# Decoder layer on one core: the inputs of the next batch moved into the tail of this one, eight FFN slices beside them

## The chip, the cores and the metric

The kernel runs on one core of a Trainium2 chip. The metric is the device time of one execution in microseconds (us). Five engines run their own instruction streams and meet at semaphores: PE (TensorE, matmuls), DVE (VectorE), ACT (ScalarE), POOL (GpSimd) and SP (SyncE, which here only issues transfers).

## The reference, cut to what matters

Four batches of 512 rows of 512 channels; one decoder layer, each of three parts followed by a layer norm of the sum:

```python
x = layernorm(x + attn(x, Wq, Wk, Wv, Wp))      # 16 heads of 32; ternary weights
x = layernorm(x + wkv(w, u, k=x, v=ctx))        # a scan over time for every channel
x = layernorm(x + ffn(x))                       # silu(x Wg) * (x Wu), then Wd; 1408 wide
```

In attn every linear layer quantises its input rows to 8 bits by their own maximum, and so are q, k, v (by row and head), the softmax weights, the output y (by row and head) and the projected y. wkv is a recurrence with a decay and a bonus for the present step, a quotient of two such sums.

## The kernel before, in words

Rows are handled in tiles of 128 (NT = 4 a batch), channels in chunks of 128 (NC = 4), heads in pairs (PT = 8 a tile, PB = 32 "pairs" p a batch). Weights stay in SBUF. Each engine's program is one fixed order written by hand; a loop over batches b calls on each engine the same three stages.

- attention_inputs(b). scale_x (line 855): row maxima of x, the scales xs; gx, the maximum over a partition's rows, goes to POOL, where L350 (PARTITION_ALL_REDUCE) makes gx_all of it. round_x (L496, ACT) makes integers on a grid, SP transposes them (turn_x, L259), PE multiplies by the Q, K and V weights (project_x, L673), DVE takes maxima by head and scales (scale_qkv, L891 to L905, and quantise_qkv, L912), ACT copies q twice and the high halves of k and v (split_qkv, L503, L509), POOL makes their low halves (kv_low, L362), SP transposes q and k (turn_qk, L267, L269). Beside them go the first six FFN slices (INPUT_SLICES) of batch b - 1.
- An FFN slice k: PE's gate and up products (L788), Silu on ACT (L615), the product with up on DVE (L1124, signals hidden_ready), its high half on ACT (L621), its low half on POOL (L448, hidden_pair_ready). The next slice's gate waits for silu_done, its up for hidden_ready, its DVE step for hidden_pair_ready. There are NI = 11 a batch. Then four down products (L801), 22 matmuls each.
- attention(b). For each pair p: two score matmuls (L684), two row maxima (L918), two biases on POOL (L370), two exps on ACT (L537), one transposing transfer of the weights on SP (L277), 16 small matmuls on PE (L700) LAGS (4, 4, 6, 6) pairs later. Scores have three buffers (DEEP), so the scores of pair p wait for the exps of pair p - 3. After a tile's eight pairs, project() runs it through rescaling, transposing (turn_y, L284), the output projection (L742) and the x1 sum (L1013), in numbered steps spread over the following pairs; step 15 is the high and low halves of y on ACT and POOL, 18 the projection, 20 its rounding, 23 the sum. Of tiles 2 and 3 this comes behind the last pair: the tail. There measure_x1 and normalise_x1 finish x1, PE transposes it (turn_x1, L749), and the slices 6 to 10 of batch b - 1 run.
- wkv(b). ACT takes e = exp (L578); DVE scans (denominator, L1032; numerator, L1040); POOL weighs e with v (L403) and checks the reciprocal (L407); ACT takes Ln and Exp of it (L582, L585); divide and complete (L1049, L1056) leave wkv in vT. PE's down products of batch b - 1 stand ahead of the transposes back (turn_wkv, L759). add_wkv, measure_x2 and normalise_x2 make x2, split and transposed to x2T (L593, L412, L291); the results of batch b - 1 are normalised beside it (third_measure, third_root, third_normalise) and stored. round_x(b + 1, 0) and its Q, K, V product are issued here already.

After batch 3 its own FFN follows alone: 11 slices and four down products. POOL also reduces gu once, between the inputs and the attention of batch 0 (L346). SP fetches the next x once x1 is done (L324), and the next vT after wkv's transposes, behind turn_x2 (L332).

The order around the change is that of the functions below.

## Time and profile before

| | us |
|---|---|
| median of three runs | 933.25 (929.31 to 934.45) |
| the profiled execution | 929.62 |
| its span, first to last instruction | 927.8 |
| busy in it: DVE, PE, ACT, POOL | 627.0, 549.6, 392.5, 290.1 |
| mean granted clock of PE, share of full | 0.724 |

A line of a timeline has start and length in us, engine, line of the kernel, operation, what it writes and reads, how many instructions are merged (x), and in brackets the idle time before it with what ended it; "issue" there means that the profile shows nothing that the engine waited for. Times are from the span's start.

### The profile page before, as it was taken

What the parts mean: (1) busy time and instruction counts of PE and PEld (TensorE: products, weight loads), DVE (VectorE), ACT (ScalarE), POOL (GpSimd) and SP (SyncE); (2) the same over time, 40 slices, a digit from 0 to 9 for tenths busy, and PEclk for the clock granted to TensorE, in tenths of its full rate; (3) what the DMA queues carried; (4) which work ended last, traced back from release to release, by engine and by line L of the source; (5) the groups of instructions that cost most, each with busy time, mean ns of one, the idle gap of its engine ahead of it and who ended that gap; (6) DMA issues with size and microseconds to landing.
All of it is one profiled execution on the core that took longest, in us unless ns stands there. A gap on an engine that the chain in (4) does not pass through costs nothing.

```text
span 927.8 us, 11026 instructions
## 1 busy us (share of the span) xinstructions
PE 549.6 (59%) x3816; PEld 247.8 (27%) x3816; DVE 627.0 (68%) x1195; ACT 392.5 (42%) x792; POOL 290.1 (31%) x468
## 2 busy tenths in 40 slices
PE   0624653215856557674857557854766556952987
PEld 0202222111313233331313233321323222421433
DVE  6775775696958655797958754796967764696114
ACT  3226762212458652502458651412448661421320
POOL 0122231422433212433433312534242232524222
PEclk9855565557975568977975557977885567975999
DMA  5525863575338660105329660105229671003001
GB/s 193 147 57 90 139 112 60 116 127 108 69 60 152 114 103 12 46 23 130 64 55 155 119 105 11 46 23 131 54 45 158 114 115 23 0 12 79 1 0 46
DMA packets 223352, 74.54 MB, mean 80 GB/s; under 512 B 212544, under 2 KB 213952, under 8 KB 223296
## 3 DMA queue, kind: packets, MB, share of 16 engines
q1 hardware_dynamic: 218512, 65.32, 37.4%
q0 software_dynamic: 2480, 4.33, 2.5%
q10 hardware_dynamic: 2304, 4.20, 1.2%
q8 instruction: 30, 0.49, 0.2%
q14 instruction: 26, 0.21, 0.1%
HBM read 21.51 MB, written 4.19 MB: 28 GB/s over the span
## 4 chain that ended last, share of the span: by engine, by line
DVE 44%; PE 23%; DMA 11%; issue 8%; ACT 7%; POOL 6%; SPq 0%; DVEq 0%; POOLq 0%; ACTq 0%
PE score_bank L788 10%; DVE neg_max L918 8%; PE y_bank L742 6%; DMA arena<-arena 5%; ACT wide L537 4%; DMA weightT<-wide 3%; DVE wide L901 3%; DVE raw_max L891 3%; DVE rows L1032 3%; PE score_bank L673 2%; DVE wide L1040 2%; PE score_bank L801 2%; DVE rows L1034 2%; POOL arena L394 2%; DMA x2T<-arena 2%
## 5 line engine op out<-in xcount | busy, mean ns | idle before, releaser
L537 ACT ACTIVATE wide<-score_bank,exp_bias,sc 128x512 f16<-128x512 f32 x256 | 195.7, 782 | 78.2 <-POOL exp_bias L370 76.2
L918 DVE TENSOR_REDUCE neg_max<-score_bank 128x1 f32<-128x512 f32 x256 | 161.6, 679 | 28.0 <-PE score_bank L684 27.0
L370 POOL TENSOR_SCALAR exp_bias<-neg_max,sc 128x1 f32<-128x1 f32 x256 | 68.6, 268 | 187.2 <-DVE neg_max L918 174.9
L700 PE MATMUL y_bank<-v_pair,weightT 128*128 128x32 f16 x2048 | 75.2, 187 | 62.1 <-DMA weightT<-wide 44.1
L684 PE MATMUL score_bank<-kT,qT 64*128 64x512 f16 x256 | 82.8, 544 | 43.4 <-ACT wide L537 36.0
L788 PE MATMUL score_bank<-x2T,gT 128*128 128x512 f16 x352 | 93.4, 413 | 22.7 <-issue 22.7
L801 PE MATMUL score_bank<-dT,hT 128*128 128x512 f16 x352 | 87.6, 415 | 31.3 <-DVE o_tile L1133 21.7
L742 PE MATMUL y_bank<-ternT,arena 128*128 128x512 f16 x128 | 56.3, 620 | 70.3 <-DMA arena<-arena 70.3
L673 PE MATMUL score_bank<-ternT,rows 128*128 128x512 f16 x192 | 61.2, 476 | 61.5 <-DVE wide L901 28.5
L788 PE MATMUL score_bank<-x2T,uT 128*128 128x512 f16 x352 | 89.8, 402 | 11.5 <-DVE o_tile L1124 11.4
L700 PEld LDWEIGHTS y_bank<-v_pair,weightT 128*128 128x128 f16 x2048 | 63.8, 103 | 109.8 <-DMA weightT<-wide 75.2
L448 POOL TENSOR_TENSOR hT<-o_tile,hT 128x512 f16<-128x512 f32 x44 | 51.3, 1165 | 133.4 <-ACT hT L621 133.4
L1124 DVE SCALAR_TENSOR_TENSOR o_tile<-score_bank,us_n,o_tile 128x512 f32<-128x512 f32 x44 | 32.9, 747 | 87.4 <-PE score_bank L788 46.5
L615 ACT ACTIVATE o_tile<-score_bank,gs_n 128x512 f32<-128x512 f32 x44 | 30.1, 685 | 102.8 <-PE score_bank L788 102.8
L398 POOL TENSOR_TENSOR rstd<-var_eps,minus_half 128x1 f32<-128x1 f32 x48 | 31.6, 662 | 90.1 <-DVE var_eps L1020 89.5
L801 PEld LDWEIGHTS score_bank<-dT,hT 128*128 128x128 f16 x352 | 36.4, 105 | 81.7 <-DVE o_tile L1133 23.2
L593 ACT CAST arena<-x_rows 128x512 f16<-128x512 f32 x16 | 9.7, 614 | 110.4 <-DVE x_rows L1026 93.6
L788 PEld LDWEIGHTS score_bank<-x2T,gT 128*128 128x128 f16 x352 | 36.6, 105 | 71.4 <-issue 39.7
L362 POOL TENSOR_TENSOR k_pair<-arena,k_pair 128x512 f16<-128x512 f32 x16 | 18.5, 1155 | 114.6 <-ACT v_pair L509 114.6
L537 ACT ACTIVATION_READ_ACCUMULATOR wide<-score_bank,exp_bias,sc 128x1 f32 x256 | 53.0, 207 | 0.0
L788 PEld LDWEIGHTS score_bank<-x2T,uT 128*128 128x128 f16 x352 | 34.8, 102 | 60.7 <-DVE o_tile L1124 17.9
L503 ACT COPY arena<-wide 128x1024 f16<-128x1024 f16 x16 | 16.7, 1045 | 75.9 <-DVE wide L901 75.9
(122 smaller groups left out, 845.5 us busy)
## 6 DMA issues: line engine op xcount, KB each, us to landing
x_in<-x SPq DMA_DIRECT2D x4, 1024.0 KB, 5.4
arena<-wT SPq DMA_DIRECT2D x4, 1024.0 KB, 8.9
vT<-ctxT SPq DMA_DIRECT2D x4, 1024.0 KB, 6.1
out<-o_tile ACTq DMA_DIRECT2D x16, 256.0 KB, 2.0
weightT<-wide SPq DMA_TRANSPOSE x128, 3.3
gT<-gateT POOLq DMA_DIRECT2D x1, 1408.0 KB, 13.1
uT<-upT POOLq DMA_DIRECT2D x1, 1408.0 KB, 18.7
dT<-downT POOLq DMA_DIRECT2D x1, 1408.0 KB, 25.0
```

Source lines behind the costliest of these rows:

```text
L370: g.tensor_scalar(exp_bias[:, p % 4, half:half + 1], neg_max[:, p % 4, half:half + 1], sc[:, at:at + 1], LOG_GRID, ALU.mult, ALU.add).then ...
L398: g.tensor_tensor(rstd[which][:, t % 2, :], var_eps[which][:, t % 2, :], minus_half[:], ALU.pow).then_inc(rstd_ready[which], 1)
L448: g.tensor_tensor(hT[:, k, 1, :], hidden, hT[:, k, 0, :], ALU.subtract).then_inc(hidden_pair_ready, 1)
L537: a.activation(w_int[:, g % RING, half * T:(half + 1) * T], score_bank[:, 2 * (p % DEEP) + half, :], ACT.Exp, bias=exp_bias[:, p % 4, half ...
L673: last = te.matmul(score_bank[:, w + t % 2, :], xT[:, t % 2, c, :], ternT[:, w, c, :], start=(c == 0), stop=(c == NC - 1))
L684: te.matmul(score_bank[:, 2 * (p % DEEP) + half, :], qT[at, j, t * P:(t + 1) * P], kT[at, j, :], start=True, stop=True).then_inc(scores_do ...
L700: last = te.matmul(y_bank[:, t % 2, head * HD:(head + 1) * HD], weightT[:, g % WRING, half * NT + c, :], v_pair[:, c, head, part, :], star ...
L742: last = te.matmul(product_bank(t), yT_pair[:, i, :], ternT[:, 3, i % NC, :], start=(i == 0), stop=(i == 2 * NC - 1))
L788: last = te.matmul(bank, weights[:, i % NC, k * P:(k + 1) * P], x2T[:, i, :], start=(i == 0), stop=(i == 2 * NC - 1))
L801: last = te.matmul((FG, FU)[t % 2], hT[:, i, part, t * P:(t + 1) * P], dT[:, i, :], start=(i == 0 and part == 0), stop=(i == NI - 1 and pa ...
L918: v.tensor_reduce(neg_max[:, p % 4, half:half + 1], score_bank[:, 2 * (p % DEEP) + half, :], AX.X, ALU.max, negate=True).then_inc(max_done, 1)
L1124: v.scalar_tensor_tensor(out=hidden, in0=FU, scalar=us_n[:, k:k + 1], in1=silu, op0=ALU.mult, op1=ALU.mult).then_inc(hidden_ready, 1)
```

## The change

attention_inputs(b) is no longer a stage. For batch 0 the inputs run ahead of the loop. For the others they are spread:

- x of batch b + 1 is fetched by SP at the start of attention(b) into x_next (a part of arena) and again, as residual, into x1_rows in wkv(b), between turn_x2(1) and turn_x2(2); x_in is gone. The next vT is fetched ahead of turn_x2(0).
- In attention(b): the row maxima on DVE at pairs 16 to 19, xs and gx at 21, the norm steps (input_scales) at 24; reduce_gx(b + 1) on POOL behind the biases of pair 22; round_x of tiles 0 and 1 on ACT at 25 and 28, their transposes on SP at 28 and 31; the products of tile 0 on PE at step 34.
- between(b), the tail, holds the rest of the inputs of b + 1 and slices 0 to 7 of batch b - 1 (BETWEEN_SLICES = 8). turn_x1 comes behind them, for all tiles at once.
- wkv(b) holds slices 8 to 10 among the scans, and the down products as before.
- PE starts attention(b + 1) behind turn_wkv, once e_ready and down_read allow it. x2_rows and c_value are doubled, grid has its own place in wide, WRING is 6 for 7.

Cut to its core. What the new functions replace stands in the functions printed above; renamed buffers are left out:

```diff
-WRING = 7
+WRING = 6
...
-INPUT_SLICES = NT + 2
+BETWEEN_SLICES = 8
...
+        x_next = arena[:, 0:NT, :]
...
+            def attention(b):
+                if b + 1 < B:
+                    if b:
+                        sp.wait_ge(wkv_chunk_ready, b * NC)
+                    else:
+                        sp.wait_ge(weight_ternary, NW)
+                    sp.dma_start(x_next, xd[:, (b + 1) * NT:(b + 2) * NT, :]).then_inc(x_loaded, 16)
                 for p in range(PB):
                     turn_weights(b, p)
                     for t in range(2):
                         if since(t, p) == 15:
                             turn_y(b, t)
+                    if b + 1 < B and p in (28, 31):
+                        turn_x(b + 1, (p - 28) // 3)
+
+            def between(b):
+                n = b + 1
                 turn_y(b, 2)
+                if n < B:
+                    turn_x(n, 2)
+                    turn_q(n, 0)
+                    turn_k(n, 0)
                 turn_y(b, 3)
-                    sp.dma_start(x_in[:], xd[:, (b + 1) * NT:(b + 2) * NT, :]).then_inc(x_loaded, 16)
+                if n < B:
+                    turn_x(n, 3)
+                    for t in range(1, NT):
+                        turn_q(n, t)
+                        turn_k(n, t)
+
+            def wkv(b):
+                n = b + 1
+                if n < B:
+                    sp.wait_ge(wkvT_done, n * NT)
+                    sp.dma_start(vT[:], cd[:, n * NC:(n + 1) * NC, :]).then_inc(ctx_loaded, 16)
                 turn_x2(b, 0)
+                turn_x2(b, 1)
+                if n < B:
+                    sp.wait_ge(x2_summed, n * NT)
+                    sp.dma_start(x1_rows[:], xd[:, n * NT:(n + 1) * NT, :]).then_inc(residual_loaded, 16)
+                turn_x2(b, 2)
+                turn_x2(b, 3)
...
+                        first_root(b, 0)
+                    if p == 22 and b + 1 < B:
+                        reduce_gx(b + 1)
+
+            def between(b):
                 project(b, 2, 15)
+                kv_low(b + 1, 0)
                 project(b, 3, 15)
+                ffn_slice(b - 1, 0)
+                first_root(b, 1)
+                kv_low(b + 1, 1)
+                ffn_slice(b - 1, 1)
+                first_root(b, 2)
+                kv_low(b + 1, 2)
+                ffn_slice(b - 1, 2)
+                ffn_slice(b - 1, 3)
+                first_root(b, 3)
+                ffn_slice(b - 1, 4)
+                kv_low(b + 1, 3)
+                for k in range(5, BETWEEN_SLICES):
+                    ffn_slice(b - 1, k)
...
+                weigh(b, 0)
+                weigh(b, 1)
+                weigh(b, 2)
+                ffn_slice(b - 1, 8)
+                weigh(b, 3)
+                ffn_slice(b - 1, 9)
+                ffn_slice(b - 1, 10)
                 for c in range(NC):
+                    check_denominator(b, c)
                 third_root(b - 1, 0)
                 third_root(b - 1, 1)
                 second_root(b, 0)
                 second_root(b, 1)
+                add_residual(b - 1, 2)
                 x2_low(b, 0)
                 x2_low(b, 1)
                 second_root(b, 2)
                 second_root(b, 3)
+                add_residual(b - 1, 3)
                 third_root(b - 1, 2)
                 x2_low(b, 2)
+                x2_low(b, 3)
                 third_root(b - 1, 3)
...
+                if b and t == 0:
+                    act.wait_ge(pair_weighed, b * PB)
+                if b >= 2 and t < 2:
+                    act.wait_ge(x2T_in[t], landed((b - 1) * NT - 2 + t))
...
+                    if p in (25, 28):
+                        round_x(b + 1, (p - 25) // 3)
+
+            def between(b):
+                n = b + 1
                 project(b, 2, 15)
+                round_x(n, 2)
+                split_qkv(n, 0)
+                project(b, 3, 15)
+                silu_gate(b - 1, 0)
                 project(b, 2, 20)
+                hidden_high(b - 1, 0)
+                round_x(n, 3)
+                silu_gate(b - 1, 1)
+                split_qkv(n, 1)
+                hidden_high(b - 1, 1)
+                silu_gate(b - 1, 2)
+                split_qkv(n, 2)
+                hidden_high(b - 1, 2)
+                silu_gate(b - 1, 3)
                 project(b, 3, 20)
+                hidden_high(b - 1, 3)
+                silu_gate(b - 1, 4)
+                hidden_high(b - 1, 4)
+                split_qkv(n, 3)
+                for k in range(5, BETWEEN_SLICES):
+                    silu_gate(b - 1, k)
+                    hidden_high(b - 1, k)
...
+                for k in range(BETWEEN_SLICES, NI):
+                    silu_gate(b - 1, k)
+                    hidden_high(b - 1, k)
...
+            def inputs(b, t):
+                if b == B:
+                    return
+                if t == 0:
+                    order = (Q, K, V)
+                else:
+                    order = (V, Q, K) if t % 2 else (Q, K, V)
+                for i, w in enumerate(order):
+                    if t and i == 1:
+                        pe.wait_ge(scaled_done, b * NT + t)
+                    last = project_x(b, t, w)
+                last.then_inc(qkv_done, 1)
...
+                    if p == PB + 2:
+                        pe.wait_ge(exp_done, 2 * (b + 1) * PB)
+                        inputs(b + 1, 0)
                     for t in range(3):
                         project(b, t, since(t, p))
+
+            def between(b):
+                n = b + 1
+                ffn_slice(b - 1, 0)
+                inputs(n, 1)
+                ffn_slice(b - 1, 1)
                 project(b, 3, 18)
+                inputs(n, 2)
+                ffn_slice(b - 1, 2)
+                ffn_slice(b - 1, 3)
+                inputs(n, 3)
+                for k in range(4, BETWEEN_SLICES):
+                    ffn_slice(b - 1, k)
+                pe.wait_ge(x1_ready, n * NT)
+                if n < B:
+                    pe.wait_ge(scaled_done, (n + 1) * NT)
+                for c in range(NC):
+                    turn_x1(b, c)
...
+                for k in range(BETWEEN_SLICES, NI + NT):
...
+            def next_x(b, p):
+                if b == B:
+                    return
+                if p in (16, 17, 18, 19):
+                    t = p - 16
+                    dve.wait_ge(x_loaded, (b + 1) * 16)
+                    chain.step(v.tensor_reduce(xm[:, t:t + 1], x_next[:, t, :], AX.X, ALU.max, apply_absolute_value=True))
+                if p == 21:
+                    chain.wait()
+                    finish_scale_x(slice(0, NT))
+                    largest_x()
+                if p == 24:
+                    input_scales(b)
...
+                    next_x(b + 1, p)
                     if p == 26:
                         measure_x1(b, 0)
                     if p == 29:
                         normalise_x1(b, 0)
+
+            def between(b):
+                n = b + 1
                 for step in (14, 14.5, 15):
                     project(b, 2, step)
+                scale_qkv(n, 0)
+                quantise_qkv(n, 0)
                 for step in (9, 10, 12, 12.5, 13, 13.5, 14, 14.5, 15):
                     project(b, 3, step)
                 for step in (19, 19.5, 20, 20.5):
                     project(b, 2, step)
+                ffn_slice(b - 1, 0)
                 measure_x1(b, 1)
                 project(b, 2, 23)
+                scale_qkv(n, 1)
+                quantise_qkv(n, 1)
                 normalise_x1(b, 1)
+                ffn_slice(b - 1, 1)
                 measure_x1(b, 2)
+                scale_qkv(n, 2)
+                quantise_qkv(n, 2)
+                ffn_slice(b - 1, 2)
+                for step in (19, 19.5, 20, 20.5):
+                    project(b, 3, step)
                 normalise_x1(b, 2)
+                ffn_slice(b - 1, 3)
+                project(b, 3, 23)
                 measure_x1(b, 3)
+                ffn_slice(b - 1, 4)
+                scale_qkv(n, 3)
                 normalise_x1(b, 3)
+                quantise_qkv(n, 3)
+                for k in range(5, BETWEEN_SLICES):
+                    ffn_slice(b - 1, k)
...
+                denominator(b, 0)
+                denominator(b, 1)
+                ffn_slice(b - 1, 8)
+                denominator(b, 2)
+                denominator(b, 3)
+                ffn_slice(b - 1, 9)
                 numerator(b, 0)
                 numerator(b, 1)
+                ffn_slice(b - 1, 10)
                 numerator(b, 2)
                 numerator(b, 3)
                 divide(b, 0)
                 divide(b, 1)
                 complete(b, 0)
                 complete(b, 1)
+                scale_down(b - 1, 0)
                 divide(b, 2)
+                add_residual(b - 1, 0)
                 divide(b, 3)
+                complete(b, 2)
+                complete(b, 3)
+                third_measure(b - 1, 0)
+                scale_down(b - 1, 1)
+                add_residual(b - 1, 1)
+                third_normalise(b - 1, 0)
                 third_measure(b - 1, 1)
                 add_wkv(b, 0)
                 add_wkv(b, 1)
+                third_normalise(b - 1, 1)
                 measure_x2(b, 0)
                 measure_x2(b, 1)
                 add_wkv(b, 2)
+                scale_down(b - 1, 2)
                 normalise_x2(b, 0)
                 normalise_x2(b, 1)
+                add_wkv(b, 3)
                 measure_x2(b, 2)
                 measure_x2(b, 3)
+                scale_down(b - 1, 3)
                 third_measure(b - 1, 2)
```

## Rows read from the trace of the kernel before

**Rows 1.** The page: busy us of the engines over the span

```profile
PE 549.6 (59%) x3816; PEld 247.8 (27%) x3816; DVE 627.0 (68%) x1195; ACT 392.5 (42%) x792; POOL 290.1 (31%) x468
```

**Rows 2.** Windows by stage: start:end, length, busy us of each engine, clock, DMA, GB/s

```profile
76.39:144.46 68.07, 41.04 (x538) 20.05 (x538) 49.85 (x112) 52.30 (x132) 19.81 (x66) 0.58 0.80 127
144.46:174.85 30.39, 11.39 (x79) 6.58 (x80) 14.23 (x43) 2.59 (x6) 5.53 (x7) 0.61 0.16 30
...
204.00:270.72 66.72, 44.35 (x166) 18.76 (x166) 48.07 (x85) 23.26 (x34) 24.19 (x27) 0.81 0.36 71
270.72:339.20 68.48, 40.84 (x538) 20.08 (x538) 50.32 (x114) 52.42 (x132) 19.01 (x63) 0.57 0.75 123
339.20:379.50 40.30, 28.26 (x161) 13.40 (x162) 17.45 (x43) 11.40 (x17) 10.19 (x10) 0.81 0.18 39
379.50:412.70 33.20, 22.12 (x88) 9.12 (x89) 31.56 (x40) 9.68 (x14) 14.49 (x10) 0.85 0.07 27
412.70:481.62 68.92, 44.64 (x166) 18.64 (x166) 53.18 (x96) 23.47 (x34) 27.91 (x31) 0.80 0.37 80
```

**Rows 3.** Timeline, inputs of batch 1: start, us, engine, line, what

```profile
226.83 1.76 DVE L891 TENSOR_REDUCE raw_max<-score_bank 128x48 f32<-128x1536 f32 x1
...
232.02 1.23 DVE L912 TENSOR_TENSOR arena<-wide,kv_step 128x1024 f32<-128x1024 f16 x1
...
250.79 1.76 DVE L891 TENSOR_REDUCE raw_max<-score_bank 128x48 f32<-128x1536 f32 x1 [0.43 <-PE score_bank L673]
```

**Rows 4.** Timeline of POOL around its all-reduces, and DVE's values for them

```profile
11.51 0.38 POOL L350 PARTITION_ALL_REDUCE gx_all<-gx  x1 [9.79 <-issue]
...
69.02 0.38 POOL L346 PARTITION_ALL_REDUCE gu_all<-gu_max  x1 [6.03 <-DVE gu_max L845]
76.11 2.02 POOL L370 TENSOR_SCALAR exp_bias<-neg_max,sc 128x1 f32<-128x1 f32 x6 [6.71 <-issue]
...
225.54 0.38 POOL L350 PARTITION_ALL_REDUCE gx_all<-gx  x1 [6.18 <-issue]
234.51 1.16 POOL L362 TENSOR_TENSOR k_pair<-arena,k_pair 128x512 f16<-128x512 f32 x1 [8.59 <-ACT v_pair L509]
...
217.25 0.15 DVE L864 TENSOR_REDUCE gx<-xm 128x1 f32<-128x4 f32 x1
...
68.20 3.68 DVE L918 TENSOR_REDUCE neg_max<-score_bank 128x1 f32<-128x512 f32 x6
```

**Rows 5.** Timeline, attention 1: first weights to reach PE; then batch 2's first input products

```profile
277.19 0.51 PEld L700 LDWEIGHTS y_bank<-v_pair,weightT 128*128 128x128 f16 x16 [3.17 <-DMA weightT<-wide]
...
425.51 4.94 PE L673 MATMUL score_bank<-ternT,rows 128*128 128x512 f16 x12 [9.04 <-DMA rows<-rows]
```

**Rows 6.** The page's DMA issues: size, median us to landing

```profile
x_in<-x SPq DMA_DIRECT2D x4, 1024.0 KB, 5.4
...
vT<-ctxT SPq DMA_DIRECT2D x4, 1024.0 KB, 6.1
```

**Rows 7.** Timeline of ACT: table load and first exps of the scan

```profile
378.20 1.28 ACT L578 ACT_TABLE_LOAD   x1
379.50 2.42 ACT L578 ACTIVATE arena<-score_bank,e_shift 128x512 f32<-128x512 f32 x4
```

**Rows 8.** Timeline, last FFN: hidden of its first and last slice, down products

```profile
861.47 0.75 DVE L1124 SCALAR_TENSOR_TENSOR o_tile<-score_bank,us_n,o_tile 128x512 f32<-128x512 f32 x1 [9.75 <-PE score_bank L788]
...
897.34 0.75 DVE L1124 SCALAR_TENSOR_TENSOR o_tile<-score_bank,us_n,o_tile 128x512 f32<-128x512 f32 x1 [2.70 <-POOL hT L448]
...
900.02 20.85 PE L801 MATMUL score_bank<-dT,hT 128*128 128x512 f16 x88 [3.42 <-POOL hT L448]
```

**Rows 9.** Timeline, second numerator and down products of the scan, last third_normalise

```profile
394.87 1.40 DVE L1042 SCALAR_TENSOR_TENSOR arena<-arena,now_gain,wide 128x511 f32<-128x511 f32 x1
...
396.92 12.49 PE L801 MATMUL score_bank<-dT,hT 128*128 128x512 f16 x44 [7.78 <-DVE o_tile L1133]
...
427.18 0.55 DVE L1026 TENSOR_SCALAR o_tile<-o_tile,mean_var,rstd 128x512 f32<-128x512 f32 x1 [0.86 <-POOL rstd L398]
```

288 lines of the change are left out of this document (103 added, 185 removed).

## The prediction

> **What bounds the kernel now.** Read the page's head first [rows 1]: DVE is the busiest engine at 627.0 us of 927.8 (68%), PE 59%. No engine is full, so the question is which stages run beside one another. The windows by stage [rows 2] answer it for the second batch, 270.72 to 481.62: attention from first to last exp takes 68.48 us, with ACT busy for 52.4; the tail (last two projections, x1, five FFN slices) 40.30, with DVE busy for only 17.45; the scan 33.20, with DVE busy for 31.56; then x2, the inputs and six slices, 68.92 until the next first exp, with DVE busy for 53. The tail has room on every engine, the scan has none on DVE. The inputs stand alone with slices; their pitch is 8.0 us a tile (226.83 to 250.79, three tiles [rows 3]), a DVE chain.
>
> The other thing to see is POOL around its all-reduce [rows 4]. The reduction is 0.38 us long. Before one, POOL sits 6.18 us for "issue" (219.36 to 225.54), the gx values being there since 217.40. For gu it sits 6.03, though gu_max, named as releaser, came last, just ahead of DVE's maxima of 68.20. And after it the bias, whose maximum was there before 69.0, starts only at 76.11, again 6.71 of "issue". I read this as POOL changing its code before the reduction and back after it, so a reduction holds POOL for 6.2 + 0.4 + 6.7 = 13.3 us. Before, for batches 1 to 3, both lie where POOL has nothing else to do: 8.6 us idle till k_pair. The GPSIMD Engine Reference (Instruction dispatch) of the Trainium skill has the first call to a freshly loaded kernel pay some 6 us of code load; by that, counted once for a reduction, the sum below would be three times 6.7 us lower. The row of the bias says that the way back is paid too, and the sum goes by it.
>
> **The change part by part.** The sum is made against the profiled execution, 929.62 us (its span 927.8).
>
> A, attentions 0 to 2. reduce_gx moves behind pair_bias(22). POOL's queue then holds the bias of pair 23, and behind it the exps, the weights and PE's next scores. 13.3 us instead of a pair's pitch of 2.1 (68.48 / 32) is 11.2 late. ACT idles 16 of its 68 us, so it could catch up; but bias 24 stands on POOL behind project(1, 15) and the scores of pair 26 on PE before project(1, 18), and both follow from exp 23. Attention 0, whose first three pairs had their maxima ready before the first exp, takes 68.07 all the same [rows 2]. I take 10.0. Bounds: 4 (one switch, less the pitch), 17 (each switch 9.8, POOL's longest idle for issue, beside the weight loads at the start [rows 4]). ACT gets two round_x of 128x512, an ACTIVATE like the scan's exps, 0.6 each [rows 7]: 1.2 more. The four maxima, xs and norm steps on DVE (about 5 us) fall in its 18 idle us, or in the stall: nothing; without that cover up to 5. WRING 6 for 7 leaves PE's lag as it was: nothing. A = 3 x 11.2 = +33.6.
>
> B, start of attentions 1 and 2. SP now issues the next x (1 MB, 5.4 us to landing [rows 6]) ahead of the first weight transposes. PE waits 3.2 us for the first of these now, with the scores of pair 5 behind it [rows 5]. I take +3 each, of 0 to 6: B = +6. In batch 0 the load lies in the wait for the gu switch. The residual fetch and the earlier vT load go past turn_x2 on SP's queue; they are in C and D.
>
> C, from batch 0 to 1. Tail now 30.39 with DVE busy for 14.23 [rows 2]. It gets four tiles of 6.4 us of DVE work (226.83 to 233.25 [rows 3]) = 25.6, behind 12 matmuls of PE that start with the last exp (4.94 [rows 5], 5.2 with the wait), and 0.6 of ACT: 45.6, +15.2. The 66.72 from wkv's transposes to the next first exp shrink to x2 alone: DVE's work for x2 is 15.0 in D, some 10.4 without the third norm of a batch before; ACT's last two copies wait some 3.6 longer for transposes that now stand behind the 1 MB of vT (6.1 [rows 6]); 1.2 for maximum and bias. 15.2, so -51.5. C = -36.3.
>
> D, twice, batches 1 to 2 and 2 to 3. The merged stage: DVE 17.45 of now + 3 slices of 0.75 + 25.6 = 45.3, and 2.4 where POOL's low halves slow the small steps (8.0 a tile less a slice [rows 3]). Waits: 5.2 PE at the head; 1.4 the Silu table, which is loaded in ACT's idle time now and then behind y_high (1.28 a load [rows 7]); 2.0 slice 3 waits for POOL, which does kv_low(2) before low half 2; 1.3 slice 4 behind inputs 3 on PE; 1.9 slice 5, whose Silu is queued behind split_qkv(3) on ACT; 5.5 slices 6 and 7 alone (3.6 a slice in the last FFN, 861.47 to 897.34 for ten [rows 8], less 0.75); 2.5 PE at 1.2 GHz after its idle (12.49 for 44 down matmuls [rows 9] against 10.4, half of the last FFN's 88); 1.9 last copy and Exp table. Together 69.4 for 40.3: +29.1. Nothing bounds the waits singly; together they lie between what DVE and PE's head leave, 55 (R2), and the parts end to end, 83 (R3); I keep to the queues' written order, which is nearest to how the inputs run now. SP: turn_y(3) is now behind turn_x(2), turn_q(0) and turn_k(0). turn_k waits for kv_low(0), some 15 us after the last exp, y_pair(3) comes at 17 or 18: nothing, and what kv_low is late beyond that, the projection is too. The two turn_x stand among the last weight transposes, where SP waits for exps: nothing.
> The scan: slices 8 to 10 go into DVE's order. The second numerator ends at +16 us now (394.87 + 1.40 against 379.50 [rows 7, 9]); with three slices and POOL's contention the last hidden is there at +19.5, its low half at +21.4. Only then may the down products start, 88 matmuls in 20.85 [rows 8], and turn_wkv stands behind them on PE. 42.5 for 33.2: +9.3. The chunks themselves are ready at +33, so what is late next is PE. On ACT, Ln and the reciprocals wait for Silu 10. There is one table load more in the scan; a load is 1.28 us and the next ACTIVATE follows 0.02 later [rows 7]. ScalarE: Activation LUTs (What ACT_TABLE_LOAD costs) of the Trainium skill puts a switch at 2.66 us with its drain; by that the two newly exposed loads would add 2.8 us to each batch that has slices. The row shows no drain, so the sum has 1.28.
> From turn_wkv to the next first exp: DVE's x2 work as now, 15.0 (412.70 to 427.73 [rows 9]); third_root(3) is now behind x2_low(3), whose transposes wait for vT: 2.6; maximum and bias 1.3: 18.9 for 68.9: -50.0. D = 2 x (29.1 + 9.3 - 50.0) = -23.2.
>
> E, batch 3. Its tail takes eight slices for five and no inputs: three more at the 3.6 of the last FFN, 10.8, less some 5.8, since y_high(3) and the low half of y no longer stand behind a slice on ACT and POOL, and PE no longer stops at turn_x1 between slices: +5.0. An end of 0 or of 10.8 is in the range. The scan +9.3. The last FFN stays. E = +14.3.
>
> Sum: 33.6 + 6.0 - 36.3 - 23.2 + 14.3 = -5.6, so 924.0 on the profiled execution. I put the median at 927 (3 us above, as the median 933.25 is 3.6 above 929.62).
>
> **The rivals.**
> R1, the way back is free or covered: A falls by 6.7 three times, 904. It is also what one code load by the skill's rule above would give. For it: only one reduction of five shows the way back, batch 0's, where PE and DMA had just begun. Against: there is nothing else that the bias waited for. 0.13.
> R2, the merged stage is bound by work alone: the waits after slice 3 overlap, 55 us for 69.4: 29 less, 895. For: DVE would be 87% busy, less than in the scan (95%). Against: every slice goes round PE, ACT, DVE, ACT, POOL in order. 0.11.
> R3, slower: the inputs don't run inside the tail, as the change says; the engines' fixed orders lay the parts end to end. Then the merged stage is 40.3 + 4 x 8.0 + 3 x 3.6 = 83, and 62 in batch 0: 44 more in all, 968. Half of the overlap lost is 946, which I take. It decides from a quarter lost (10.3 us, to 934.3). For: five orders written by hand, ACT's with some twenty steps that alternate between q, k, v, Silu and hidden. Against: PE has the K and Q products ready well ahead. 0.22.
> R4, each switch is 9.8 us under the transposes' traffic (DMA share 0.75 in attention [rows 2]), not 6.5: 3 x 6.6, 944. For: the idle at the start. Against: part of that idle is the wait for gx, as DVE's first x maxima wait for x and the weights land until then. 0.10.
>
> **How the numbers follow.** The forecast has 0.44: 927 with a range of its own of 912 to 940. My measurement bound is 0.5%, 4.65 us, what runs of this kernel can tell from no change. Of the 0.44, 0.20 is faster by more, 0.17 within, 0.07 slower. R1 and R2 are faster (0.24), R3 and R4 slower (0.32), but for 0.01 of R3 within. Faster 0.44, same 0.18, slower 0.38. The range 896 to 958 reaches from near R2 over R4 and half of R3; outside lies the worse half of R3 and a part of R2, under 0.2.
>
> **What would show it.** Right: in attentions 0 to 2 one idle time of ACT near 10 us, ended by a bias behind the all-reduce, with 6 us of "issue" on POOL on both sides; none in attention 3; last exp to first e of the scan at 46, 69, 69 and 45 us; e to turn_wkv at 29, then 42 to 43, with PE and not DVE last; turn_wkv to the next exp at 15 to 19 us. Wrong: an attention as short as now (R1), a merged stage under 60 (R2) or over 76 (R3), a switch over 8 us (R4).

## The result, and the profile after

The changed kernel takes 929.66 us in the median of 14 runs, the kernel before 932.69 beside it: a ratio of 0.9961, 95% interval 0.9942 to 0.9980. That is inside the forecast's range (896 to 958), 2.7 us above its 927. Of the sides it fell on "same", within 0.5%, near its edge; the forecast had given that 0.18 and faster 0.44. The profiled execution has 929.77 us (span 928.0) against 929.62 before, so the tables below explain a difference of 0.15 us. It is no quiet change: some 154 us were taken out in one place and given back in three others.

The page's busy times first, which answer to [rows 1]:

```profile
PE 534.5 (58%) x3816; PEld 241.8 (26%) x3816; DVE 631.2 (68%) x1192; ACT 389.1 (42%) x789; POOL 292.5 (32%) x468
```

No engine does much more or less than before. What moved shows in the windows by stage, cut at the same events as [rows 2] (first exp, last exp, first e of the scan, turn_wkv, next first exp); the columns are those of [rows 2]:

```profile
77.83:157.23 79.40, 41.63 (x538) 20.05 (x538) 53.81 (x128) 53.40 (x134) 20.17 (x67) 0.56 0.66 109
157.23:205.84 48.61, 23.86 (x123) 10.89 (x124) 41.06 (x83) 12.66 (x20) 11.36 (x11) 0.71 0.39 65
205.84:236.75 30.91, 1.42 (x8) 1.02 (x6) 29.77 (x24) 9.67 (x15) 17.63 (x13) 0.56 0.85 153
236.75:251.30 14.55, 5.01 (x22) 3.27 (x22) 11.90 (x26) 2.38 (x5) 7.07 (x10) 0.62 0.57 157
251.30:336.01 84.71, 41.69 (x538) 20.01 (x538) 53.65 (x128) 53.71 (x134) 20.15 (x67) 0.54 0.70 124
336.01:405.80 69.79, 54.99 (x262) 24.37 (x263) 45.84 (x87) 25.13 (x37) 22.66 (x21) 0.85 0.27 51
405.80:448.95 43.15, 31.37 (x132) 13.03 (x131) 36.37 (x38) 14.35 (x21) 18.38 (x13) 0.92 0.02 6
448.95:467.14 18.19, 3.76 (x23) 1.97 (x21) 14.86 (x33) 2.48 (x5) 11.37 (x13) 0.61 0.76 195
...
681.89:749.48 67.59, 42.10 (x538) 20.07 (x538) 52.06 (x117) 52.35 (x132) 19.74 (x66) 0.55 0.81 136
749.48:794.33 44.85, 38.02 (x214) 18.38 (x215) 19.62 (x47) 15.48 (x23) 13.53 (x13) 0.88 0.12 24
794.33:837.77 43.44, 31.67 (x133) 13.19 (x132) 36.37 (x38) 14.36 (x21) 18.38 (x13) 0.92 0.02 6
```

Read the merged stage of the second batch: 69.79 us with PE busy for 55 and DVE for 46, where the tail before had 40.30 with DVE busy for 17. And after turn_wkv only 18.19 us are left to the next first exp, where 68.92 were. Stage by stage, after less before, in us:

| | forecast | measured |
|---|---|---|
| attention 0 | +11.2 | +11.4 |
| attentions 1, 2 | +14.2 each | +16.3, +16.1 |
| attention 3 | 0 | -1.9 |
| batch 0: merged, scan, to next exp | +15.2, 0, -51.5 | +18.1, +1.8, -52.2 |
| batch 1: merged, scan, to next exp | +29.1, +9.3, -50.0 | +29.4, +10.0, -50.7 |
| batch 2: the same | +29.1, +9.3, -50.0 | +28.8, +10.0, -51.1 |
| batch 3: merged, scan | +5.0, +9.3 | +4.3, +10.2 |
| start, end | 0, 0 | +1.4, -1.6 |
| sum | -5.6 | +0.2 |

The first loss, in the timeline of attention 1 (POOL, ACT and PE around pair 22):

```profile
306.69 0.38 POOL L385 PARTITION_ALL_REDUCE gx_all<-gx  x1 [6.43 <-issue]
...
314.57 0.60 POOL L401 TENSOR_SCALAR exp_bias<-neg_max,sc 128x1 f32<-128x1 f32 x2 [7.50 <-issue]
314.91 0.78 ACT L586 ACTIVATE wide<-score_bank,exp_bias,sc 128x512 f16<-128x512 f32 x1 [13.52 <-POOL exp_bias L401]
...
315.83 0.60 PE L746 MATMUL score_bank<-kT,qT 64*128 64x512 f16 x1 [13.24 <-ACT wide L586]
```

It is the picture of [rows 4], now with an engine behind it: POOL is held 6.43 us before the reduction and 7.50 after it, ACT stands still 13.52, PE's scores 13.24. The page's group of the exps has it in sum: idle 125.0, of it 117.9 behind exp_bias, where before it was 78.2 and 76.2 (first line after, second before).

```profile
L586 ACT ACTIVATE wide<-score_bank,exp_bias,sc 128x512 f16<-128x512 f32 x256 | 195.8, 779 | 125.0 <-POOL exp_bias L401 117.9
L537 ACT ACTIVATE wide<-score_bank,exp_bias,sc 128x512 f16<-128x512 f32 x256 | 195.7, 782 | 78.2 <-POOL exp_bias L370 76.2
```

The start of attention 1 has the forecast's second term. The group answers to the first line of [rows 5]; SP's line shows the x load ahead of the weight transposes:

```profile
252.84 0.58 SPq L328 DMA_DIRECT2D arena<-x  x1
253.52 12.10 SPq L284 DMA_TRANSPOSE weightT<-wide  x6
...
260.39 0.78 ACT L586 ACTIVATE wide<-score_bank,exp_bias,sc 128x512 f16<-128x512 f32 x1 [2.91 <-DMA weightT<-wide]
```

The exp of the fifth pair starts 260.39 - 251.30 = 9.09 us behind the first. In the kernel before it was 277.17 - 270.72 = 6.45, so +2.6; the second line is pair 23 there, for the next sections:

```profile
277.17 0.78 ACT L537 ACTIVATE wide<-score_bank,exp_bias,sc 128x512 f16<-128x512 f32 x1 [0.26 <-DMA weightT<-wide]
...
318.05 0.78 ACT L537 ACTIVATE wide<-score_bank,exp_bias,sc 128x512 f16<-128x512 f32 x1 [1.69 <-POOL exp_bias L370]
```

In the merged stage, ACT at slice 0, then PE and ACT around slices 5 to 8:

```profile
353.24 1.28 ACT L681 ACT_TABLE_LOAD   x1
354.54 0.69 ACT L681 ACTIVATE o_tile<-score_bank,gs_n 128x512 f32<-128x512 f32 x1
...
384.05 1.89 PE L853 MATMUL score_bank<-x2T,gT 128*128 128x512 f16 x8
...
391.85 0.62 ACT L565 CAST k_pair<-arena 128x512 f16<-128x512 f32 x1 [1.09 <-DVE arena L992]
392.37 0.61 ACT L565 CAST v_pair<-arena 128x512 f16<-128x512 f32 x1
392.89 0.68 ACT L681 ACTIVATE o_tile<-score_bank,gs_n 128x512 f32<-128x512 f32 x1
...
393.62 3.60 PE L853 MATMUL score_bank<-x2T,gT 128*128 128x512 f16 x8 [5.96 <-ACT o_tile L681]
...
408.24 1.28 ACT L681 ACT_TABLE_LOAD   x1
409.54 0.69 ACT L681 ACTIVATE o_tile<-score_bank,gs_n 128x512 f32<-128x512 f32 x1
```

Silu of slice 5 (392.89) stands on ACT behind the copies of k and v, though its gate product has ended at 385.9 (384.05 + 1.89), and PE idles 5.96 us before it may begin slice 6. In the scan, PE and DVE:

```profile
427.46 21.66 PE L866 MATMUL score_bank<-dT,hT 128*128 128x512 f16 x88 [5.39 <-POOL hT L495]
448.95 1.04 PE L829 MATMUL y_bank<-ident,vT 128*128 128x128 f32 x8
...
439.94 1.28 DVE L1153 SCALAR_TENSOR_TENSOR vT<-rows,arena 128x511 f32<-128x511 f32 x2
```

DVE has the last chunk of wkv at 441.2, but turn_wkv comes at 448.95: the 88 down products that wait for the low half of slice 10 end last, as forecast.

### The profile page after: what moved, and what is told of

Its sections match the earlier page's. It is cut to its first block and busy times, and to the rows that moved or that the text cites. A ratio compares the mean times of both kernels' runs of the same rounds, so it can differ in the third digit from the quotient of the medians.

```text
span 928.0 us, 11035 instructions
## 1 busy us (share of the span) xinstructions
PE 534.5 (58%) x3816; PEld 241.8 (26%) x3816; DVE 631.2 (68%) x1192; ACT 389.1 (42%) x789; POOL 292.5 (32%) x468
## 3 DMA queue, kind: packets, MB, share of 16 engines
q1 hardware_dynamic: 220096, 68.46, 38.6%
## 5 line engine op out<-in xcount | busy, mean ns | idle before, releaser
L586 ACT ACTIVATE wide<-score_bank,exp_bias,sc 128x512 f16<-128x512 f32 x256 | 195.8, 779 | 125.0 <-POOL exp_bias L401 117.9
L746 PE MATMUL score_bank<-kT,qT 64*128 64x512 f16 x256 | 85.9, 574 | 103.4 <-ACT wide L586 82.7
L866 PE MATMUL score_bank<-dT,hT 128*128 128x512 f16 x352 | 84.5, 406 | 19.6 <-POOL hT L495 19.6
L814 PE MATMUL y_bank<-ternT,arena 128*128 128x512 f16 x128 | 47.0, 534 | 42.0 <-DMA arena<-arena 41.8
L687 ACT CAST hT<-o_tile 128x512 f16<-128x512 f32 x44 | 27.1, 615 | 73.7 <-DVE o_tile L1224 73.7
L586 ACT ACTIVATION_READ_ACCUMULATOR wide<-score_bank,exp_bias,sc 128x1 f32 x256 | 52.2, 204 | 0.0
L439 POOL TENSOR_TENSOR rstd<-var_eps,minus_half 128x1 f32<-128x1 f32 x48 | 29.2, 609 | 72.6 <-DVE var_eps L1117 72.2
```

Source lines behind the costliest of these rows:

```text
L439: g.tensor_tensor(rstd[which][:, t % 2, :], var_eps[which][:, t % 2, :], minus_half[:], ALU.pow).then_inc(rstd_ready[which], 1)
L586: a.activation(w_int[:, g % RING, half * T:(half + 1) * T], score_bank[:, 2 * (p % DEEP) + half, :], ACT.Exp, bias=exp_bias[:, p % 4, half ...
L746: te.matmul(score_bank[:, 2 * (p % DEEP) + half, :], qT[at, j, t * P:(t + 1) * P], kT[at, j, :], start=True, stop=True).then_inc(scores_do ...
L814: last = te.matmul(product_bank(t), yT_pair[:, i, :], ternT[:, 3, i % NC, :], start=(i == 0), stop=(i == 2 * NC - 1))
L866: last = te.matmul((FG, FU)[t % 2], hT[:, i, part, t * P:(t + 1) * P], dT[:, i, :], start=(i == 0 and part == 0), stop=(i == NI - 1 and pa ...
```

## The experiments

The kernels of one group of runs share one chip and one set of runs of the kernel before (932.67, 931.34 and 931.37 us in the three groups). The changed kernel ran only beside the first of these, so what a kernel of another group gains on it is best taken from the ratios, 0.9961 for the changed kernel; 0.01 is 9.3 us.

### 1. Is the stall POOL's reduction, and what is it worth?

The first kernel leaves out the maxima of x of batches 1 to 3 (batch 0's gx_all serves for all); the second is the kernel before with a reduction that nobody reads.

```diff
# e1_gx_once, against the changed kernel
-                    if p == 22 and b + 1 < B:
-                        reduce_gx(b + 1)
-                dve.wait_ge(gx_all_ready, b + 1)
+                dve.wait_ge(gx_all_ready, 1)
# e2_before_plus_reduce, against the kernel before
+                    if p == 22 and b + 1 < B:
+                        g.partition_all_reduce(gu_again[:], gu_max[:], P, bass.bass_isa.ReduceOp.max)
```

> The changed kernel without its three all-reduces in attentions 0 to 2; gx_all of batch 0 serves all four batches, so the maximum over x of batches 1 to 3 is left out (it only sets the range of a grid). Theory A (a reduction holds POOL for a change of code in and one back, and nothing in the attention hides it): ACT's gap of 13 us before the exps of pair 23 goes in each of the three attentions, and as nothing was caught up after it, 3 x 11.8 = 35 us go: 894 us. Rival R1 (only one way counts, or the gap would be filled by something that is late behind it): 10 to 20 us go, 910 to 920 us, and another wait stands at pairs 23 to 26.

> The kernel before with one more all-reduce on POOL behind the biases of pair 22 in attentions 0 to 2, of values that are long there; nothing else changed. Theory A: each costs 6.4 + 0.4 + 6.7 to 7.5 us of POOL less a pair's pitch, 11 to 12 us of time: 933 + 35 = 968 us. Rival (the price belongs to the changed kernel's attention, to its extra transfer, x maxima and copies): under 20 us in all, below 953 us.

Without the three reductions: 892.87 us, ratio 0.9574 (0.9548 to 0.9599). With three more in the kernel before: 963.70, ratio 1.0346 (1.0324 to 1.0368), so +31.0 us, or 10.3 each. Both followed the theory and not its rival, the second 4 us below the theory's 968. The second kernel's POOL in attention 0:

```profile
127.54 0.38 POOL L382 PARTITION_ALL_REDUCE gu_again<-gu_max  x1 [6.30 <-issue]
134.65 0.60 POOL L371 TENSOR_SCALAR exp_bias<-neg_max,sc 128x1 f32<-128x1 f32 x2 [6.73 <-issue]
```

Nothing else of the change is in that kernel, its input has been there since the start, and both sides are paid again. The window of the first kernel's attention 1, 72.13 us for 84.71:

```profile
238.46:310.59 72.13, 41.81 (x538) 20.04 (x538) 53.47 (x128) 53.67 (x134) 19.74 (x66) 0.57 0.80 142
```

### 2. The maximum without POOL

Two ways that do the whole computation. By transfer, gx goes to HBM at pair 22 and comes back, spread over the partitions, at pair 24; DVE takes the maximum at 28. On TensorE, DVE multiplies the identity by gx, a product with ones spreads it over the partitions once the exps are done, and DVE takes the maximum ahead of scale_qkv.

```diff
# e6_reduce_by_transfer
+                    if b + 1 < B and p == 22:
+                        sp.wait_ge(gx_ready, b + 2)
+                        sp.dma_start(gx_hbm[b:b + 1, :].rearrange("o p -> p o"), gx[:]).then_inc(gx_out, 16)
+                    if b + 1 < B and p == 24:
+                        sp.wait_ge(gx_out, 16 * (b + 1))
+                        sp.dma_start(gx_row, gx_hbm[b, :].partition_broadcast(P)).then_inc(gx_back, 16)
# e11_reduce_on_tensor
+                    v.tensor_scalar(gx_diag, ident32[:], gx[:], None, ALU.mult).then_inc(gx_diag_ready, 1)
...
+                            te.matmul(FG[:, 0:P], ones[:], gx_diag, start=True, stop=True).then_inc(gx_spread, 1)
...
+                    v.tensor_reduce(gx_all[:], FG[:, 0:P], AX.X, ALU.max).then_inc(gx_read, 1)
```

> The changed kernel with the maxima of batches 1 to 3 reduced over the partitions without POOL: SP writes gx to HBM behind the weight transposes of pair 22 and fetches it back to every partition behind those of pair 24, DVE takes the maximum at pair 28. All of the reference is computed. Theory A: the gaps before pair 23 go as without any reduction, 893 us, two small transfers on SP's queue cost under 1 us each. Rival (SP waits for the landing in order, behind it the weight transposes, and the exps wait for those): a new wait of 2 to 4 us in each attention, 898 to 905 us.

The transfer: 908.50 us, ratio 0.9755 (0.9727 to 0.9784), 15 us above the 893 of the theory and 3.5 above the range of its rival. Attention 0 of it:

```profile
124.19 0.57 SPq L340 DMA_DIRECT2D gx_hbm<-gx  x1
...
127.98 1.23 SPq L295 DMA_TRANSPOSE arena<-arena  x1
...
134.84 3.60 PE L822 MATMUL y_bank<-ternT,arena 128*128 128x512 f16 x8 [7.43 <-DMA arena<-arena]
...
138.47 0.69 DVE L1106 TENSOR_REDUCE z_max<-y_bank 128x1 f32<-128x512 f32 x1 [9.16 <-PE y_bank L822]
...
140.33 0.78 ACT L594 ACTIVATE wide<-score_bank,exp_bias,sc 128x512 f16<-128x512 f32 x1 [6.64 <-POOL exp_bias L411]
```

Follow it backwards: the exp waits 6.64 us for its bias, that for DVE, which stands 9.16 us at a maximum of the projection, whose product waits for a transposing transfer issued at 127.98, with PE starting at 134.84, 6.9 us later. In the changed kernel PE follows the same transpose after 3.1 us (139.83 to 142.91). The gx transfer of 0.5 KB stands ahead of it on the same queue. The product on TensorE was made to tell this from DVE's own load:

> The changed kernel with the whole computation, but the all-reduces of batches 1 to 3 are replaced by an instruction of DVE (identity times gx), a 128x128 product of ones with it on TensorE after the last exponential of the attention, and a maximum over its PSUM bank by DVE ahead of the next batch's first scale_qkv; no custom instruction of POOL and no transfer. Theory (the stall is POOL's instruction alone, and in the run that reduced by transfer the remaining gaps of 4.0 to 7.7 us were transposes of the ring held up behind the small transfers): the gaps of ACT in front of exps 22 to 28 are gone, attentions as in the kernel with one all-reduce (69.1, 72.1, 70.6), merged stages longer by up to 1.5 us each for the instructions in front of scale_qkv: 893 + 3 x 1 = 896 us, ratio 0.963 (range 0.958 to 0.969). Rival (the gaps of the transfer's run belong to the later input_scales or to the load on DVE there): some gap of 4 us or more stays in each attention, 908 us, ratio 0.976.

897.89 us, ratio 0.9632 (0.9611 to 0.9654). The attentions are 68.57, 72.50 and 71.35 us and no idle time of ACT in them is over 3.5 us. So the gaps of the transfer went with it. The merged stages of batches 1 and 2 are 1.4 and 1.6 us longer, as expected for what stands ahead of scale_qkv.

### 3. The x load ahead of the weight transposes

```diff
# e3_x_late
-                    sp.dma_start(x_next, xd[:, (b + 1) * NT:(b + 2) * NT, :]).then_inc(x_loaded, 16)
                 for p in range(PB):
                     turn_weights(b, p)
+                    if p == 6 and b + 1 < B:
+                        sp.dma_start(x_next, xd[:, (b + 1) * NT:(b + 2) * NT, :]).then_inc(x_loaded, 16)
```

> The changed kernel with the fetch of the next x issued by SP behind the weight transposes of pair 6, not ahead of those of pair 0. Theory B (the first weight transposes queue behind its 1 MB): in attentions 1 and 2 the exps of pair 4 start 2 to 3 us sooner, the rest follows: 5 us less, 925 us; batch 0 keeps its time. Rival (the megabyte costs the same wherever it stands, as the transposes of later pairs queue behind it): no change, 930 us, with the wait moved to pairs 8 to 12.

931.16 us, ratio 0.9986 (0.9966 to 1.0006), which the changed kernel's interval meets. The theory's 925 did not come, and the rival's wait did: in attention 1 the exps of pairs 5 to 10 are 1.2 us ahead of the kernel before, and that of pair 11 is 2.9 behind it. Attention 0, whose load had been hidden, is 3.6 us longer, attentions 1 and 2 are 1.8 and 0.6 shorter. The last kernel below repeats it for attentions 1 and 2 alone.

### 4. Where should slices 8 to 10 stand?

Three kernels: all eleven slices in the merged stage; slices 8 to 10 earlier among the scans; the same with scale_down earlier on DVE.

```diff
# e5_slices_in_tail
-BETWEEN_SLICES = 8
+BETWEEN_SLICES = 11
# e4_slices_early, DVE (on POOL they stand behind weigh 1, 2 and 3)
                 denominator(b, 0)
-                denominator(b, 1)
                 ffn_slice(b - 1, 8)
+                denominator(b, 1)
+                ffn_slice(b - 1, 9)
                 denominator(b, 2)
+                ffn_slice(b - 1, 10)
                 denominator(b, 3)
# e12_early_and_scale_down, DVE, beside that
                 numerator(b, 2)
+                scale_down(b - 1, 0)
                 numerator(b, 3)
...
                 complete(b, 1)
-                scale_down(b - 1, 0)
+                scale_down(b - 1, 1)
```

> The changed kernel with all eleven slices in the tail (BETWEEN_SLICES 11) and none in the scan. Theory (slices in the scan cost its 10 us only because the down products start behind the last of them, and turn_wkv behind those; in the tail a slice alone costs its pace of 3.6 us): the scan falls from 43 to 33 us, the tails grow by 10.8: 929 to 932 us, no change. Rival (slices 8 to 10 are hidden in the scan, and its 10 us have another cause, the table load or POOL's contention): the scan stays above 38 us and the time grows by 15 us or more, to 945.

943.79 us, ratio 1.0128 (1.0107 to 1.0149). The merged stages grow by 9 to 12 us, the scans fall only to 37.6, 37.5 and 38.1, where 33.2 was the stage without slices. The theory's 929 to 932 is out. The rival was near in time (945), but not for its reasons, the table load or POOL. PE in the second batch's scan says why (the 44 matmuls are down products 2 and 3):

```profile
439.00 11.62 PE L863 MATMUL score_bank<-dT,hT 128*128 128x512 f16 x44 [16.47 <-DVE o_tile L1227]
```

Down products 0 and 1 had been through since 422.5. The third reuses the first's bank and waits 16.47 us for scale_down(0), which the change's order on DVE puts behind complete(1). In the kernel before it stood behind numerator(1), and the wait was 7.78 [rows 9].

> The changed kernel with slices 8, 9 and 10 one behind each of the first three denominators in DVE's order, and behind weigh 1, 2, 3 on POOL; the same work. Theory (the scan is 10 us longer only since the down products wait for the low half of slice 10, which DVE's order puts at 21 us): that half is there at 14 to 15 us, the 21 us of down products end at 36, and then the chunks (ready at 35) and not PE are last: scan 36 to 37 us for 43.2, three times, 20 us less: 909 us. Rival (DVE's contention with POOL, and Ln, Exp behind the Silu table, hold the scan): it stays above 41, 925 us or more.

919.70 us, ratio 0.9868 (0.9835 to 0.9901): scans of 40.8, 40.2 and 38.6 for 43.2 to 43.4, between the two theories. The same wait shows here, 4.64 us, and 1.77 and 1.71 in the other two scans, whose first 44 matmuls take 12.5 and 12.6 us:

```profile
420.74 9.67 PE L866 MATMUL score_bank<-dT,hT 128*128 128x512 f16 x44 [3.25 <-POOL hT L495]
435.05 11.87 PE L866 MATMUL score_bank<-dT,hT 128*128 128x512 f16 x44 [4.64 <-DVE o_tile L1233]
```

> The changed kernel with slices 8 to 10 behind denominators 0, 1 and 2 on DVE, and scale_down(0) between numerators 2 and 3, scale_down(1) behind complete(1). Theory (the rest of the scan phase's +10 us is down products 2 and 3 waiting for DVE's late scale_down(0) and (1)): the 44 matmuls of downs 2 and 3 follow the first 44 with no gap over 1 us, and the scan phase falls from 40.8, 40.2 and 38.6 of the kernel with early slices to 36.4 to 37.5 us: 920 - 4 - 3.5 - 2 = 910 us, ratio 0.976 (range 0.972 to 0.981). Rival (the chunks themselves come later, and end last): scans stay over 39 us, 918 us or more, ratio 0.985.

905.71 us, ratio 0.9712 (0.9686 to 0.9737). The 88 run through, and the scans are 33.9, 33.9 and 36.7, two of them better than expected, with the ratio just below the expected range:

```profile
420.70 19.23 PE L866 MATMUL score_bank<-dT,hT 128*128 128x512 f16 x88 [3.25 <-POOL hT L495]
```

So in batches 1 and 2 three slices fit into the scan at a cost of 0.7 us (33.87 for 33.20), where the change paid 10. Some of the rest comes back behind it: from turn_wkv to the next exp these batches take 18.97 and 18.93 us, 0.8 and 1.0 more than in the changed kernel, as turn_wkv now waits 1.41 us for DVE midway. The slices cost 1.5 to 1.7 in all. Batch 3's 36.7 is told of at the end.

### 5. Silu of slice 5 ahead of the copies of k and v

```diff
# e10_silu_first, ACT
                 hidden_high(b - 1, 4)
+                silu_gate(b - 1, 5)
                 split_qkv(n, 3)
-                for k in range(5, BETWEEN_SLICES):
+                hidden_high(b - 1, 5)
+                for k in range(6, BETWEEN_SLICES):
```

> The changed kernel with Silu 5 ahead of split_qkv(n, 3) in ACT's order; the same work. Theory (slice 5 waits because its Silu is queued behind the copies of q, k, v, and PE, 6 us idle, then runs slices 5 and 6 at its low clock): two tails of 69.9 us fall by 3 each, batches 0 and 3 stay: 924 us, ratio to before 0.990. Rival (slice 5 waits on DVE behind quantise_qkv(3) anyway): no change, 0.996.

921.07 us, ratio 0.9888 (0.9863 to 0.9912), as expected. That is 6.8 us by the ratios, and 5.8 of them are the merged stages of batches 1 and 2, 66.5 and 67.4 for 69.8 and 70.0. The wait of 5.96 us is now 3.15, for DVE's step of slice 5, which stands behind scale_qkv(3) and quantise_qkv(3), so the rival's wait is there too and keeps half:

```profile
392.07 3.22 PE L855 MATMUL score_bank<-x2T,uT 128*128 128x512 f16 x8 [3.15 <-DVE o_tile L1226]
```

### 6. Together

e9 has the transfer, the early slices and the early Silu; e13 the product on TensorE, the early slices with scale_down, and the early Silu; e14 is e13 with the x load of attentions 1 and 2 behind pair 6.

> The changed kernel with the reduction by transfers, the slices early in the scan, and Silu 5 ahead of split_qkv(3) on ACT. If the costs are separate waits of one chain they add: 37 + 20 + 6 less, 867 us. Rival (once one is gone the next is hidden behind another, DVE above all): 875 to 885 us.

> The changed kernel with four repairs together: the reduction on TensorE, slices 8 to 10 early, scale_down earlier, and Silu of slice 5 ahead of split_qkv(n, 3). If each gives what it gives alone (34 for the reduction, 20 for slices and scale_down, 8.6 for Silu): 930 - 34 - 20 - 8.6 = 867 us, ratio 0.932 (range 0.925 to 0.940). Rival (they share their waits, as the three repairs of the run before did, which kept 35 of 42 us): 878 us, ratio 0.944.

> The four repairs, and the load of the next batch's x issued behind the transposes of pair 6 in attentions 1 and 2 (in attention 0, where the setup hides it, as before). Theory (the first weight transposes queue behind that load): attentions 1 and 2 are 1 to 3 us shorter each than in the kernel with four repairs, 3 to 5 us in all, ratio to it 0.995 to 0.997. Rival (the wait only moves to where the load now stands, as the 4.0 us gap at 275.01 of the run with the late load in all attentions says): no difference over 1 us.

e9: 894.87 us, ratio 0.9599 (0.9562 to 0.9635), 10 us worse than its rival and 28 than its theory, which counted on 893 for the transfer alone. But the three together give what they gave alone: by the ratios that is 0.0206 + 0.0093 + 0.0073 below 0.9961, so 0.9589, inside the interval. The theory was wrong in the prices of the transfer and of the early slices, and not in the adding. e13: 869.81 us, ratio 0.9335 (0.9312 to 0.9358), the fastest full kernel here but for e14, which is the same within the interval: 869.33, 0.9322 (0.9298 to 0.9346). e13 is inside the range expected. Alone its parts gave 0.0329 + 0.0249 + 0.0073, which would be 0.9310; together they keep 0.0626 of 0.0651, all but some 2 us, and 0.9310 lies just outside the interval. Its windows for batch 1:

```profile
241.16:313.62 72.46, 41.18 (x538) 20.12 (x538) 52.36 (x121) 53.62 (x134) 19.92 (x66) 0.57 0.83 144
313.62:379.75 66.13, 52.58 (x264) 24.00 (x265) 47.19 (x96) 24.95 (x37) 22.68 (x21) 0.89 0.28 54
379.75:413.62 33.87, 28.57 (x132) 12.54 (x130) 31.37 (x34) 14.56 (x21) 19.36 (x12) 1.00 0.00 0
413.62:432.87 19.25, 3.75 (x23) 1.97 (x21) 16.33 (x37) 2.47 (x4) 12.13 (x15) 0.67 0.71 194
```

191.7 us for the batch's cycle, where the changed kernel has 215.8 and the kernel before 210.9. In e14 the wait of the transposes moved with the load:

```profile
253.22 0.57 SPq L337 DMA_DIRECT2D arena<-x  x1
...
262.53 0.61 PE L769 MATMUL y_bank<-v_pair,weightT 128*128 128x32 f16 x16 [4.68 <-DMA weightT<-wide]
```

Attention 1 is 72.9 us for 72.5, attention 2 71.7 for 73.0, 0.8 less in all where the theory had 3 to 5: the wait has another place, and the time is the same within the rival's 1 us.

## Why the prediction was right, and where its steps missed

**The overlap pays in full, and is paid back.** The forecast took 51.5 + 2 x 50.0 = 151.5 us out behind turn_wkv; measured are 154.0. It gave back 145.9; measured are 154.4, and start and end take 0.2 off. R3 (the overlap lost) and R2 (a merged stage of 55) are out: the stage is 69.8 and 70.0 for a forecast of 69.4.

**A, the stall in the attentions.** Idle times of 13.0, 13.5 and 12.7 us for a forecast of 10 over the pitch. In attention 1, pair 23's exp starts 63.6 us behind the first for 47.3 before. 4.5 of this was there at pair 22, so the stall is 11.8 for the 10.0 of the forecast (11.3 and 11.0 in attentions 0 and 2); and from pair 23 to 27 both kernels take 12.0: nothing is caught up, where the forecast counted on 1.2. The two round_x, forecast at 1.2, put 0.6 before pairs 26 and 29, and each is made up a pair or two later. Experiment 1 has the price from both sides: 10.3 each added to the kernel before, and 892.87 with them gone (36.8 in all). R1 (the way back is free) is out. The GPSIMD Engine Reference (Instruction dispatch) of the Trainium skill has a first call to a freshly loaded kernel pay some 6 us; the 6.43 ahead of the reduction agrees with that, the 7.50 behind it comes on top, and the measurement decides. R4 (9.8 us a switch) is out too: none in an attention was over 7.5. That it is code that is loaded was argued, not shown; shown is that the time hangs on this one instruction of POOL.

**B, the start of attentions 1 and 2.** +3 forecast, +2.6 measured for the fifth pair. In attention 1 the exps are 2.6 us late up to pair 9, 3.3 at pairs 14 to 19, and 4.5 at pair 22. The 0.7 us between the first two stays open. The last 1.2 is DVE's next_x, the four maxima with xs and gx, which the sum put at nothing: it comes in two steps of 0.6, at pairs 20 and 22, in attentions 0, 1 and 2 alike and in both kernels without the reduction; attention 3, which has no next_x, and e2, which has the reduction but no next_x, do not have it. With the stall's 1.8 more and the 1.2 of round_x that did not come, this makes attention 1 2 us longer than forecast, and attention 2 likewise. Without any reduction they are still 72.1 and 70.6 for 68.4 and 67.6.

**C, batch 0.** The merged stage was forecast too short by 2.9 and the scan by 1.8. In the merged stage DVE is busy for 41.1 us of 48.6, forecast 39.8, and idle for 7.6, forecast 5.8. In the scan one step of denominator takes 4.35 us, where the one at the same place in the kernel before takes 1.57 (180.74):

```profile
211.87 4.35 DVE L1131 SCALAR_TENSOR_TENSOR rows<-arena,now_gain,rows 128x511 f32<-128x511 f32 x1
```

POOL has just issued the three loads of the FFN weights (209.04 to 211.94), which now stand behind the last kv_low; in the kernel before they were issued from 173.65 to 176.58, as the scan began. No experiment moves them, so the cause stays open.

**D and E.** The merged stage was right to 0.6 us. Of its items two were tried: slice 5's wait, put at 1.9, was worth 3.3 and 2.6 a stage, so it was undersized and others together oversized; and three slices more, at 3.6 each by the forecast's rule, cost 10.8 and 9.3 (experiment 4). The scan was forecast at +9.3, measured +10.0, with the right end: PE, by the low half of slice 10 and the down products behind it. What the forecast took for the cost of three slices, though, is the cost of their place. Moved forward by one to three steps of the scan, and with scale_down where the third down product needs it, they lengthen the scan by 0.7 us in batches 1 and 2, where the down products run at full clock, and by 3.5 in batch 3, where they begin at half. The prediction did not name scale_down, which the diff moved back as well; in the changed kernel this costs nothing yet, as the 88 products run through. Two of its readings are off by less than a microsecond: the second numerator ends at +16.8 and not +16, and 12.49 against 10.4 is 2.1 where the sum has 2.5.

**The table loads.** The two newly exposed loads, ahead of the Silu of slices 0 and 8, take 1.28 us each, and the next ACTIVATE follows 0.02 later (353.24 to 354.54, 408.24 to 409.54). The 2.66 us a switch of ScalarE: Activation LUTs (What ACT_TABLE_LOAD costs) of the Trainium skill would, as an estimate from its figure, have added 2.8 us a batch; the trace does not have it, and the measurement decides.

**The sum.** -5.6 forecast, +0.2 measured on the profiled execution: 2.9 and 1.8 in batch 0, 4 in attentions 1 and 2, 1.4 at the start and 2.2 in the three other scans one way, against 1.9 in attention 3, 1.6 at the end, 2.5 behind turn_wkv and 0.7 in batch 3's tail the other. The median was put 3 us above the profiled sum and came 2.7 above the forecast. So the total is nearer than its parts deserve: that about half of the misses cancel, and that the time stayed in the range's middle, is in part luck. The mechanism, an overlap paid back by the stall, the fuller merged stage and the later down products, is the one that was forecast.

## What to carry to other kernels

A stage that is moved under cover takes its rare instructions with it: a reduction of 0.38 us that stood in POOL's idle time for nothing cost 10 to 12 us each once the softmax's biases were queued behind it. Look for each moved instruction at what its engine's queue holds behind it, transfers included. When work is put into a full stage, its place in the order matters more than its size: the same three slices lengthen the scan by 10 us or by 0.7, by where they and the read of the bank that their products reuse stand.

## What the runs showed of the hardware

- PARTITION_ALL_REDUCE holds POOL for 5.9 to 6.4 us before and 6.7 to 7.5 us after its 0.38 us, in the middle of a stream of other POOL work, at each of its six uses at pair 22 (three in the changed kernel, three in e2).
- A plain transfer on the queue of transposing ones delays the transposes behind it at both sizes seen: 1 MB of x by 2.6 us at the start of an attention (and the weights behind it by 4.68 where it stood at pair 6), and with 0.5 KB of gx ahead, a transpose issued at 127.98 let PE start only at 134.84, 6.9 us later for the 3.1 without it.
- DVE's steps stretch beside POOL's two-input steps. In the changed kernel's second scan the same step of denominator takes 1.57 us beside POOL's weigh and 0.75 after it:

```profile
406.63 5.99 POOL L447 TENSOR_TENSOR arena<-arena,vT 128x512 f32<-128x512 f32 x3 [0.91 <-ACT arena L641]
...
411.60 1.57 DVE L1131 SCALAR_TENSOR_TENSOR rows<-arena,now_gain,rows 128x511 f32<-128x511 f32 x1
...
418.70 0.75 DVE L1131 SCALAR_TENSOR_TENSOR rows<-arena,now_gain,rows 128x511 f32<-128x511 f32 x1
```

- The granted clock differs between batches for the same work. In e12, after an idle time of 3.25 us in both, the down products begin at 1.00 (2.4 GHz) in batch 1 and at 0.51 (1.2 GHz) in batch 3, and take 19.23 and 22.07 us. These 2.8 us are the whole difference between its scans of 33.9 and 36.7. In e14 the products of batch 1, too, begin at 0.53 and take 21.94 us:

```profile
792.30:798.30 6.00, 6.00 (x15) 2.17 (x16) 5.93 (x6) 5.15 (x9) 2.31 (x2) 0.51 0.00 0
420.70:426.70 6.00, 6.00 (x28) 2.75 (x29) 5.93 (x6) 5.16 (x9) 2.29 (x2) 1.00 0.01 3
```
